# Self loops, row normalisation and residual bias moved in the MLP stage of a graph network

### What is the reference?

```python
h = jnp.maximum(_layernorm(x, axis=-1), 0.0)
# L0: GIN
agg = jax.ops.segment_sum(h[src], dst, num_segments=N_NODES)
h = (1.0 + eps) * h + agg
h = h @ W1 + b1                              # 128 -> 512
mu = jnp.mean(h, axis=-1, keepdims=True)
var = jnp.var(h, axis=-1, keepdims=True)
h = (h - mu) * jax.lax.rsqrt(var + LN_EPS) * ln_g + ln_b
h = jax.nn.gelu(h, approximate=False)
x = x + h @ W2 + b2                          # 512 -> 128
# L1: GCN, three times, with self loops in the edge list
h = jnp.maximum(_layernorm(x, axis=-1), 0.0)
src = jnp.concatenate([edge_index[0], loops]); dst = jnp.concatenate([edge_index[1], loops])
deg = jax.ops.segment_sum(jnp.ones(src.shape[0], x.dtype), dst, num_segments=n)
dinv = jax.lax.rsqrt(jnp.maximum(deg, 1.0))
h = jax.nn.relu(segment_sum((h @ W1)[src] * norm[:, None], dst, n) + b1)
```

### What was edited?

The two additions of the identity to the adjacency's diagonal move from behind the MLP's loop on VectorE into its step 25 (of 29), with one more wait, for the degree rows. The normalisation `(h - mean) * rstd` leaves VectorE: VectorE makes the shift `-mean * rstd` of a tile (128x1), and ScalarE applies scale and shift in an Identity activation one tile ahead of the GELU. The addition of the output bias to a block of the residual (128x640) goes from VectorE to GpSimd, two steps before the tile where it stood.

```diff
--- before.py
+++ after.py
@@ -39,6 +39,7 @@
 PAIR_ROWS = 50
 MLP_LAG = 4
 AGG_LAST = 8
+DIAGONAL_AT = 25
 DEG_STEP = 21
 DEG_AT = 20
 DEG_GELU = 15
@@ -169,6 +170,7 @@
     bcol = take(2)
     hmv = take(6).rearrange("p (b s) -> p b s", b=3)
     hrstd = take(4)
+    hshift = take(4)
     mean_var = take(TILES * 2)[:, :].rearrange("p (t s) -> p t s", t=TILES)
     rstd = take(TILES + 1)[:, 0:TILES]
     shift = take(TILES + 1)[:, 0:TILES]
@@ -351,6 +353,7 @@
     s_hve = sem("hidden_variance_plus_eps_ready")
     s_hrs = sem("hidden_rstd_ready")
     s_hn = sem("hidden_normalised")
+    s_hsh = sem("hidden_shift_ready")
     s_hnT = sem("hidden_transposed")
     s_gel = sem("gelu_ready")
     s_o = sem("mlp_product_ready")
@@ -622,6 +625,13 @@
 
         for g in range(TILES):
             hidden_powers(g)
+            if g >= 2 and (g - 2) % BT == 0:
+                m = (g - 2) // BT
+                xs = xnew if m == 0 else x_next if m == 1 else G[:, blk(m), :]
+                pool.wait_ge(s_w, 16 * 5)
+                pool.wait_ge(s_xb[min(m, 2)], 16 if m < 2 else 16 * 4)
+                pool.tensor_tensor(xs, xs, brow[:, 0, :].unsqueeze(1).broadcast_to([P, BT, D]), ALU.add)\
+                    .then_inc(s_xbb, 1)
             if g > BT and (g - 3) % BT == 0:
                 norm_power(1, (g - 3) // BT - 1)
             if g >= DEG_AT:
@@ -739,7 +749,17 @@
         act.wait_ge(s_w, 16 * 6)
         act.wait_ge(s_ast[0], 16 * 2)
         act.wait_ge(s_ast[1], 16 * 2)
+        def normalise(g):
+
+            n = g % 3
+            act.wait_ge(s_hsh, g + 1)
+            act.activation(hid[n], hid[n], ACT.Identity, bias=hshift[:, n:n + 1], scale=hrstd[:, n:n + 1])\
+                .then_inc(s_hn, 1)
+
+        normalise(0)
         for g in range(TILES):
+            if g + 1 < TILES:
+                normalise(g + 1)
             gelu(g)
             if g == DEG_GELU:
                 act.wait_ge(s_dgr, 1)
@@ -1380,6 +1400,13 @@
 
         dve.wait_ge(s_w, 16 * 5)
         for g in range(TILES + 4):
+            if 2 <= g < TILES + 2:
+                n = (g - 2) % 3
+                dve.wait_ge(s_hrs, g - 1)
+                if g >= 5:
+                    dve.wait_ge(s_hn, g - 4)
+                dve.scalar_tensor_tensor(out=hshift[:, n:n + 1], in0=hmv[:, n, 0:1], scalar=-1.0,
+                                         in1=hrstd[:, n:n + 1], op0=ALU.mult, op1=ALU.mult).then_inc(s_hsh, 1)
             if g < TILES:
                 b = g % 3
                 if g >= 3:
@@ -1389,10 +1416,6 @@
             if g >= 4:
                 m, q = divmod(g - 4, BT)
                 xs = xnew if m == 0 else x_next if m == 1 else G[:, blk(m), :]
-                if q == 0:
-                    dve.wait_ge(s_xb[min(m, 2)], 16 if m < 2 else 16 * 4)
-                    dve.tensor_tensor(xs, xs, brow[:, 0, :].unsqueeze(1).broadcast_to([P, BT, D]), ALU.add)\
-                        .then_inc(s_xbb, 1)
                 dve.wait_ge(s_o, g - 2)
                 if q == 0:
                     dve.wait_ge(s_xbb, m + 1)
@@ -1401,12 +1424,10 @@
             if g < TILES:
                 dve.wait_ge(s_hb, g + 1)
                 dve.bn_stats(hstat, hid[b]).then_inc(s_hbn, 1)
-            if 2 <= g < TILES + 2:
-                n = (g - 2) % 3
-                dve.wait_ge(s_hrs, g - 1)
-                dve.tensor_scalar(hid[n], hid[n], hmv[:, n, 0:1], hrstd[:, n:n + 1], ALU.subtract, ALU.mult)                    .then_inc(s_hn, 1)
             if g < TILES:
                 dve.wait_ge(s_hbn, g + 1)
+                if g >= 3:
+                    dve.wait_ge(s_hn, g - 2)
                 dve.bn_aggr(hmv[:, b, :], hstat).then_inc(s_hmv, 1)
                 dve.wait_ge(s_hmv, g + 1)
                 dve.tensor_scalar(hrstd[:, b:b + 1], hmv[:, b, 1:2], LN_EPS, None, ALU.add).then_inc(s_hve, 1)
@@ -1418,6 +1439,13 @@
                 norm_start(1, m)
             if g == DEG_AT:
                 degree_roots()
+            if g == DIAGONAL_AT:
+                dve.wait_ge(s_agg, 2 * BLOCKS)
+                dve.wait_ge(s_dgr, 1)
+                dve.wait_ge(s_at, 16 * BLOCKS)
+                dve.tensor_tensor(diagonal(0, TILES - 1), diagonal(0, TILES - 1),
+                                  ident16.unsqueeze(1).broadcast_to([P, TILES - 1, P]), ALU.add).then_inc(s_self, 1)
+                dve.tensor_tensor(last_diagonal, last_diagonal, ident16, ALU.add).then_inc(s_self, 1)
             if g in ENDED_AT:
                 c = ENDED_AT.index(g)
                 dve.wait_ge(s_dinv, c + 1)
@@ -1427,11 +1455,6 @@
         dve.wait_ge(s_dinv, BLOCKS)
         norm_end(1, BLOCKS - 1, True)
         low_part(1, BLOCKS - 2)
-        dve.wait_ge(s_agg, 2 * BLOCKS)
-        dve.wait_ge(s_at, 16 * BLOCKS)
-        dve.tensor_tensor(diagonal(0, TILES - 1), diagonal(0, TILES - 1),
-                          ident16.unsqueeze(1).broadcast_to([P, TILES - 1, P]), ALU.add).then_inc(s_self, 1)
-        dve.tensor_tensor(last_diagonal, last_diagonal, ident16, ALU.add).then_inc(s_self, 1)
 
         low = rest[:, 0, :].rearrange("p (h n) -> p h n", h=2)
         bound_steps = [0]
```

### What does the profiler show before the change?

One profiled execution on the slowest core, in us unless ns is written; L12 is line 12 of the kernel. 1 busy time (PEld: TensorE's weight loads), 2 busy tenths in 40 slices (PEclk: granted clock), 3 DMA queues, 4 the chain that ended last, 5 costly groups with the idle time before them and its releaser, 6 DMA issues.

```text
span 1423.2 us, 20568 instructions
## 1 busy us (share of the span) xinstructions
PE 1256.9 (88%) x5884; PEld 718.2 (50%) x5884; DVE 962.0 (68%) x3035; ACT 519.5 (36%) x935; POOL 64.7 (5%) x72
## 2 busy tenths in 40 slices
PE   3777687799869999995999999989999999749997
PEld 1223233355457777773555555445555544437775
DVE  8999888876752333434888888858888888742332
ACT  7566676643450010003533333444333334430100
POOL 3000000001320000002000000000000000020000
PEclk9978878899979999996999999999999999979999
DMA  6000000047610000107133333330333330960011
GB/s 181 1 1 1 10 1 10 10 142 297 276 28 0 0 1 22 25 0 160 26 81 67 79 81 81 81 81 17 74 73 81 81 87 2 404 237 0 0 37 36
DMA packets 194883, 102.30 MB, mean 72 GB/s; under 512 B 161671, under 2 KB 186478, under 8 KB 194798
## 3 DMA queue, kind: packets, MB, share of 16 engines
q1 hardware_dynamic: 194798, 101.36, 25.0%
HBM read 30.44 MB, written 26.67 MB: 40 GB/s over the span
## 4 chain that ended last, share of the span: by engine, by line
PE 73%; DVE 17%; issue 4%; DVEq 3%; ACT 2%; DMA 0%; SPq 0%; POOL 0%; ACTq 0%
PE psum L907 24%; PE psum L1058 19%; PE psum L1068 19%; DVE adjacency L1288 6%; DVE arena L1261 4%; PE psum L988 2%; PE psum L949 2%; PE psum L854 2%; PE psum L872 2%; DVEq L1288 1%; DVEq L1277 1%; PE psum L1039 1%; PE psum L937 1%; DVE arena L1256 1%; PE psum L926 1%
## 5 line engine op out<-in xcount | busy, mean ns | idle before, releaser
L907 PE MATMUL psum<-adjacency,arena 128*128 (+1 forms) x2500 | 349.5, 301 | 26.2 <-issue 17.3
L1058 PE MATMUL psum<-arena 128*128 (+1 forms) x700 | 307.1, 541 | 1.5 <-ACT arena L780 1.5
L907 PEld LDWEIGHTS psum<-adjacency,arena 128*128 128x128 f16 x2500 | 244.0, 98 | 125.8 <-issue 24.7
L1068 PE MATMUL psum<-adjacency,arena 128*128 128x448 f32 x700 | 300.1, 538 | 3.4 <-DVE adjacency L1590 3.4
L1590 DVE CUSTOM_DVE_ANT_0 adjacency<-adjacency 128x448 f32<-128x448 f32 x350 | 213.9, 623 | 19.6 <-PE psum L1058 9.1
L1583 DVE CUSTOM_DVE_ANT_0 adjacency<-adjacency,psum 128x448 f32<-128x448 f16 x350 | 215.0, 617 | 9.4 <-PE psum L1058 5.7
L872 PE MATMUL psum<-arena 125*128 125x500 f16 x400 | 159.6, 462 | 67.0 <-DVE arena L1261 64.8
L795 ACT ACTIVATE adjacency<-adjacency,arena 128x448 f32<-128x448 f32 x350 | 197.3, 655 | 44.4 <-DVE arena L1607 44.4
L1068 PEld LDWEIGHTS psum<-adjacency,arena 128*128 128x128 f32 x700 | 132.3, 189 | 133.6 <-issue 112.5
L673 ACT ACTIVATE arena<-psum 128x500 f16<-128x500 f32 x276 | 158.9, 588 | 93.1 <-PE psum L872 53.4
L1058 PEld LDWEIGHTS psum<-arena 128*128 128x128 f32 x700 | 129.0, 189 | 123.0 <-issue 107.9
(11 more groups left out here) (181 smaller groups left out, 819.9 us busy)
## 6 DMA issues: line engine op xcount, KB each, us to landing
adjacency_by_src<-adjacency SPq DMA_DIRECT2D x5, 4000.0 KB, 23.1
adjacency<-adjacency_by_src SPq DMA_DIRECT2D x2, 8800.0 KB, 25.5
adjacency<-adjacency SPq DMA_DIRECT2D x1, 4000.0 KB, 17.5
x_after_l<-arena SPq DMA_DIRECT2D x10, 320.0 KB, 11.2
arena<-x_after_l SPq DMA_DIRECT2D x10, 320.0 KB, 3.5
arena<-in_x SPq DMA_DIRECT2D x8, 320.0 KB, 4.2
adjacency<-adjacency_by_src SPq DMA_DIRECT2D x1, 2400.0 KB, 10.2
early_aggregates<-arena SPq DMA_DIRECT2D x4, 320.0 KB, 2.4
```

The costliest lines, as they stand in the source:

```text
L907: last = pe.matmul(psum[:, bank, 0:HALF], parts_of(p)[:, tt // BT, k, tt % BT, :], A[:, tt, ds(c * BW + h * HALF, HALF)], start=start, sto ...
L1058: pe.matmul(psum[:, j % SBANKS, 0:SW], HT[:, j * P:(j + 1) * P], HT[:, ds(c * SW, SW)], start=True, stop=True).then_inc(s_s, 1)
L1068: pe.matmul(psum[:, 5 + b, 0:SW], H[:, j, :], Z[b][:, j, :], start=(j == 0), stop=(j == TILES - 1))\
```

### How long did it take before?

| | us |
|---|---|
| median of three runs | 1425.71 (1425.18 to 1426.45) |
| the profiled execution | 1425.04 |
| its span | 1423.2 |
| TensorE matmuls busy | 1256.9 (88%) |
| VectorE busy | 962.0 (68%) |
| ScalarE busy | 519.5 (36%) |
| GpSimd busy | 64.7 (5%) |
| aggregation matmuls, L907 | 349.5 busy, 24% of the chain that ended last |
| VectorE's normalisation, L1407, from 310 to 416 us | 13.3 in 25 instructions |
| the bias on the residual, L1394, same stretch | 4.1 in 5 |

### What was expected?

The prediction took a 2.99 us loop through VectorE to bound MLP tiles after the degree sums, then TensorE's 2.8 us. The diagonal's 4.9 us and the MLP's 1.5 summed to about 6 us: 1419.7 us, range 1417.0 to 1424.0.

### Faster or slower?

New time over old: 0.995, so faster.

The changed kernel takes 1419.22 us (median of 6 runs, 1418.07 to 1420.84) against 1426.12 us (median of 6, 1425.18 to 1428.22): ratio 0.995, 95% interval 0.9938 to 0.9962. That is 6.9 us faster by the medians; the interval covers 5.4 to 8.8 us. The forecast of 1419.7 us was met, though not by the terms that it was summed from.

A forecast was written before the change was run, and what follows sets the result against it.

The forecast's parts named there:

- The MLP: GNN's MLP behind the degree sums: round falls from 2.99 us to TensorE's 2.8, giving 1 to 1.5 us over six or seven tiles.
- The last four tiles: End of the MLP, where ScalarE carries two splits, GELUs and now normalisations: no gain expected, perhaps a small loss.
- The bias on GpSimd: In the MLP: the bias add leaves VectorE, about 0.8 us gained once.
- The diagonal: Hand-over to first aggregation: self loops added at step 25 let TensorE start near 407 to 409, leaving tile 7 4.9 us earlier.
- The way to be slower: VectorE at step 25 holds last shifts behind diagonal's 2 us or adjacency's save, delaying ScalarE: 1430 us; slower had chance 0.06.

### Why the time was forecast rightly and two of its terms were not

**Main cause.** The change makes the kernel 6.9 us faster (1426.12 to 1419.22) mainly because the normalisation of a tile's rows no longer waits, in VectorE's in-order queue, behind the residual update, which itself waits for TensorE's output product. Before, each round behind the degree sums went transposes, output product, update, statistics, normalisation, next transposes: 2.99 us. After, a round takes 2.4 to 2.5 us, and TensorE's own work and the way through VectorE and ScalarE are about equally long. With the normalisation alone moved to ScalarE the kernel took 1420.21 us against 1426.15 (interval 3.4 to 6.6 us faster). With nothing moved off VectorE, and only the normalisation put ahead of the update in its queue, it took 1418.10 us against 1426.26 (5.6 to 10.4 us faster). At the end of the second layer's first weight product these two were 5.35 and 7.7 us ahead of the kernel before. So it is the place in the queue that counts; ScalarE was one way to leave it, and not the cheapest.

**The MLP, forecast at 1 to 1.5 us: right mechanism, mis-sized; it gave 4.75 us.** The forecast saw that a round went from transposes through the output product, VectorE's update, statistics and normalisation to the next transposes, 2.99 us, and that is what the trace shows. What would bind next it put too high: TensorE's round was put at 1.06 + 0.66 + 1.09 = 2.8 us, where it is 0.86 + 0.44 + 1.09 = 2.4 us. The 1.06 was taken from rounds with degree matmuls between the products, and the 0.66 from transposes that TensorE had stood for. The kernel before has both at 0.86 and 0.44 us where aggregation matmuls stand between them (315 to 329 us). So a round fell by 0.54 us and not by 0.2. From the degree sums to the split of the next layer the stretch fell from 23.5 to 19.8 us. Another 1.6 us came up to the end of the degree sums, where the forecast saw nothing: a round with degree matmuls inside takes 4.36 us in both kernels, but as they began TensorE had stood for 0.73 us before, until the normalisation ended at 337.3 us, and no longer does. The other 0.8 us it was ahead already when they began (331.94 against 332.78). In the experiments with the normalisation on ScalarE or earlier in VectorE's queue this gain was 1.1 to 2.1 us; with the bias alone moved it was 0.3.

**The last four tiles, "no gain, perhaps a small loss": right.** 15.5 us became 16.0. ScalarE is busy there nearly without a break, with splits of the next layer, GELUs and now three normalisations of 0.8 us. The additions to the diagonal stand in the chain there too: with them put back behind the loop the stretch took 15.3 us. With nothing else changed it took 14.4 us with the normalisation on ScalarE, and 12.3 with it on VectorE but put ahead of the update. So ScalarE's load cost 2.1 us there.

**The bias on GpSimd, forecast at 0.8 us within the MLP: no gain in the total.** Moved alone it gave 1427.05 us against 1426.15 (ratio 1.0013, interval 1.0004 to 1.0023), slightly slower. The MLP itself ended 1.7 us earlier, and two of the five additions had stood in the chain before (at 335.1 and 377.2 us, 0.74 us each). But the aggregation behind it began at the low clock, its first 28 matmuls taking 6.84 us instead of 5.32, so 0.4 us was left at the first weight product, and later layers lost that and more. A block takes 1.55 us on GpSimd against 0.82 on VectorE.

**The diagonal, forecast at 4.9 us: the wait was named, its length and its price were not.** TensorE does start the next layer's aggregation at once, 12.1 us earlier than before, and then waits for the column sums, as forecast. But the term took the positive weights to be ready 7.6 us after the last output product, as before. They came after 8.4, since one issue of their load took 1.53 us instead of 0.43, and the column sums behind them took 0.76 us instead of 0.44. And the clock was left out: TensorE stood for 3.54 us, its granted clock fell from 2.4 to 1.2 GHz, and the next 100 matmuls took 15.21 us instead of 13.58. So of the 4.9 us the later column sums left 3.7 (12.9 us from the last output product to their end before, 9.2 after), and the low clock took 1.6 of these: 2.1 remained. With the diagonal moved alone the kernel took 1425.41 us against 1426.15, not distinguishable from before; with the diagonal put back in the changed kernel it took 1420.42, 1.2 slower than with it by the medians (the intervals overlap) and 1.7 behind at the first weight product.

**Where that gain went is shown by one edit.** With the column sums behind tile 14 instead of tile 6 of the first aggregation block, and nothing else, the changed kernel took 1411.57 us, 7.7 faster by the medians, and 6.4 of that stood at the end of the first weight product. The aggregation then runs through, at the full clock from 405 us on. The early diagonal let TensorE start, and the column sums kept it from going on.

**The way to be slower** (the diagonal's 2 us on VectorE hold back the last shifts) hardly came about. ScalarE waited 0.3 us for the last shift. With the diagonal alone moved the MLP ended at 408.84 us against 409.20.

The forecast total was met because a term of 1.5 us that was worth 4.75 and one of 4.9 us that was worth 2.1 made up for each other. That is luck: by their own measured sizes the order of the two terms was the reverse.

### What carries over to other kernels?

In a software pipeline over several in-order engines, look in the chain of waits for an instruction that is ready but queued behind one that waits for another engine, and try its place in the queue before moving it elsewhere: here a reordering gave 8.2 us by the medians, where the move to another engine gave 5.9. When a late dependency is taken away, follow the engine to its next wait and count the pause and the low clock behind it; a start 12 us earlier was worth 2 us until the wait in its way was moved as well. Size the round that will bind next from a stretch in which TensorE never stands for its instructions, by the distance of their starts, not from durations read behind a wait or amid other kinds of work.

### What did the runs show that was not expected?

- The low clock moves rather than vanishes. With the normalisation alone moved, the last output product ran at the full clock and the MLP ended at 402.43 us, but the first 28 aggregation matmuls then took 6.73 us. With the bias on GpSimd too the MLP ended at 404.25 and they took 5.30. With the normalisation only put first it was 400.49 and 6.32, with the bias alone moved 407.51 and 6.84, in the kernel before 409.20 and 5.32. The first two kernels were within 0.2 us of each other at the end of the first weight product.
- Stretches of the same code in later layers differ from profile to profile: 50 matmuls of the attention's weighted sum took 19.04 us (from 1211.79) in the kernel before and 20.74 us (from 1204.16) in the changed one, where the granted clock was 0.50 from 1205.5 to 1207.5 us. That 1.7 us is about as large as the diagonal's whole gain. Of the eight profiled executions five had such a stretch at 20.5 to 20.7 us, and the kernel before, the one with the later column sums and the one with the diagonal put back had none. The end of a change's own stretch shows its effect more sharply than the span does.
